# Two attention blocks on 8 cores: layer 0's context order, the norms' constant, and y's offset product are rearranged

## The diff under test

The context products of layer 0's first head are finished before most of the second head's. The constant of the norms is added by VectorE to each channel's variance, except in x's first half and in the last norm's second half. The offset product of y is split by output half: the first stays between y's halves, the second stands behind y in the place of three warming products. The group average of y's first half stands behind the third block, no longer inside it, and that of the second half one tile sooner. VectorE adds y's bias half by half, and GpSimd makes `out_base` later.

```diff
-            attention(1, range(NT - 2))
-            for h in range(CH):
-                attention(h, range(NT - 2, NT)).then_inc(att_mm, 1)
+            attention(1, range(2))
+            attention(0, range(NT - 2, NT)).then_inc(att_mm, 1)
+            attention(1, range(2, NT)).then_inc(att_mm, 1)
...
-            def y_offset():
-
-                pe.wait_ge(m_raw_ready, CH)
-                for oh in range(CH):
-                    for c in range(CH):
-                        mm = pe.matmul(y_bias_ps(oh), lhsT=m_raw[:, c, tile(oh)], rhs=gn_off[:, X, c:c + 1], start=c == 0, stop=c == CH - 1)
+            def y_offset(oh):
+
+                pe.wait_ge(m_raw_ready, oh + 1)
+                for c in range(CH):
+                    mm = pe.matmul(y_bias_ps(oh), lhsT=m_raw[:, c, tile(oh)], rhs=gn_off[:, X, c:c + 1], start=c == 0, stop=c == CH - 1)
                 mm.then_inc(y_bias_mm, 1)

             pe.wait_ge(avg_yo_ready, 1)
             y_block(0, 0)
             y_block(0, 1)
-            y_offset()
-            average_eps(Y, 0)
-            y_block(1, 0, between=lambda: group_average(Y, 0))
+            y_offset(0)
+            y_block(1, 0)
+            group_average(Y, 0)
             y_block(1, 1)
-            keep_awake(Y, WARM_Y)
+            y_offset(1)
...
             pe.wait_ge(y_ready, CH * NJ)
-            average_eps(Y, 1)
-            for t in range(2):
-                kv(0, t, 0)
+            kv(0, 0, 0)
             group_average(Y, 1)
-            for t in range(2, NT - 2):
+            for t in range(1, NT - 2):
                 kv(0, t, 0)
...
-            average_eps(O, 0)
...
             def moments(s, c):
...
                 if s != X:
                     dve.tensor_tensor(mean, mean, bias(s, c), ALU.add).then_inc(gn_stats[s][c], 1)
-                    dve.wait_ge(gn_stats[s][c], NJ + 2)
+                if (s, c) != (X, 0):
+                    dve.tensor_scalar(var, var, EPS, None, ALU.add).then_inc(gn_stats[s][c], 1)
+                dve.wait_ge(gn_stats[s][c], moment_steps(s, c))
...
+            def y_bias_out(h):
+
+                dve.wait_ge(y_bias_mm, h + 1)
+                dve.tensor_tensor(y_bias[:, h:h + 1], y_bias_ps(h), col(V_B0, h), ALU.add).then_inc(y_bias_ready, 1)
+
             for j in range(NJ):
                 y_statistics(0, j)
-            dve.wait_ge(y_bias_mm, 1)
-            dve.tensor_tensor(y_bias[:, :], psum[:, 7, 0:CH], vecs[:, V_B0, :], ALU.add).then_inc(y_bias_ready, 1)
+            y_bias_out(0)
             aggregate(Y, 0)
...
             normalise(Y, 0, 0, yn, ys, yn_ready)
+            y_bias_out(1)
             y_low(0, 0)
```

More of the change, by code:

```diff
@@ L161, in two_attention_blocks @@
         MEAN, SQUARE, NEG_MEAN = range(3)
-        WARM_STATS, WARM_Y = 4, 3
+        WARM_STATS = 4
         WIDE_STATS, WIDE_X = 3, 4
         EARLY = NT - 2
-        warm_ps = {X: psum[:, 0, 0:P], Y: psum[:, 5, 0:P]}
+        warm_ps = psum[:, 0, 0:P]
         wide_ps = psum[:, 1, :]
@@ L234, in _, with average_eps @@
         def _(pe):
-            def average_eps(s, c):
-                matrix = avg[GROUP_X if s == X else GROUP_YO]
-                pe.matmul(gn_ps[s, c], lhsT=matrix[:, :], rhs=eps_cols[:, :], start=True, stop=False)
+            def average_eps():
+                pe.matmul(gn_ps[X, 0], lhsT=avg[GROUP_X][:, :], rhs=eps_cols[:, :], start=True, stop=False)
             def group_average(s, c):
@@ L243, in group_average, with keep_awake @@
                 pe.wait_ge(gn_moments[s][c], 2)
-                pe.matmul(gn_ps[s, c], lhsT=matrix[:, :], rhs=gn_chan[:, s, c, :], start=False, stop=True).then_inc(gn_grouped[s][c], 1)
-            def keep_awake(s, times):
+                pe.matmul(gn_ps[s, c], lhsT=matrix[:, :], rhs=gn_chan[:, s, c, :], start=(s, c) != (X, 0), stop=True).then_inc(gn_grouped[s][c], 1)
+            def keep_awake(times):
                 for _ in range(times):
-                    pe.matmul(warm_ps[s], lhsT=avg[GROUP_X][:, :], rhs=avg[GROUP_X][:, :], start=True, stop=True)
+                    pe.matmul(warm_ps, lhsT=avg[GROUP_X][:, :], rhs=avg[GROUP_X][:, :], start=True, stop=True)
             def keep_awake_wide(times):
@@ L337, in _ @@
             pe.wait_ge(eps_ready, 2)
-            average_eps(X, 0)
-            keep_awake(X, WARM_STATS)
+            average_eps()
+            keep_awake(WARM_STATS)
             pe.wait_ge(x_hi_ready[0][0], 1)
@@ L346, in _ @@
             pe.wait_ge(gn_ready[X][0], 2)
-            average_eps(X, 1)
             group_average(X, 1)
@@ L421, in y, with y_block @@
                 return mm
-            def y_block(h, j, between=None):
+            def y_block(h, j):
                 y(h, j, m_hi, x_hi, True, False)
                 y(h, j, m_hi, x_lo, False, False)
-                if between is not None:
-                    between()
                 y(h, j, m_lo, x_hi, False, True).then_inc(y_mm, 1)
-            def y_offset():
-                pe.wait_ge(m_raw_ready, CH)
-                for oh in range(CH):
-                    for c in range(CH):
-                        mm = pe.matmul(y_bias_ps(oh), lhsT=m_raw[:, c, tile(oh)], rhs=gn_off[:, X, c:c + 1], start=c == 0, stop=c == CH - 1)
+            def y_offset(oh):
+                pe.wait_ge(m_raw_ready, oh + 1)
+                for c in range(CH):
+                    mm = pe.matmul(y_bias_ps(oh), lhsT=m_raw[:, c, tile(oh)], rhs=gn_off[:, X, c:c + 1], start=c == 0, stop=c == CH - 1)
                 mm.then_inc(y_bias_mm, 1)
@@ L451, in q1_first_half @@
                     for h in range(CH):
+                        if h == CH - 1 and j == NJ - 1:
+                            pe.wait_ge(y_bias_ready, CH)
                         for w in (w1_hi, w1_lo):
@@ L590, in bias, with moment_steps @@
                 return y_bias[:, c:c + 1] if s == Y else col(V_BO, c)
+            def moment_steps(s, c):
+                return NJ + 1 + (s != X) + ((s, c) != (X, 0))
             def moments(s, c):
@@ L743, in _ @@
             aggregate(Y, 1)
+            dve.wait_ge(y_bias_ready, CH)
             moments(Y, 1)
@@ L1060, in _ @@
             rstd(Y, 0)
-            pool.wait_ge(y_bias_ready, 1)
-            pool.tensor_tensor(out_base[:, :], y_bias[:, :], vecs[:, V_GB + O, :], ALU.add).then_inc(out_base_ready, 1)
             pool.wait_ge(yn_hi_ready[1], 1)
@@ L1066, in _ @@
             rstd(Y, 1)
+            pool.wait_ge(y_bias_ready, CH)
+            pool.tensor_tensor(out_base[:, :], y_bias[:, :], vecs[:, V_GB + O, :], ALU.add).then_inc(out_base_ready, 1)
             def y_base(h, j):
```

## The computation

```
# layer 0: 32 groups in the norm
xn = group_norm32(x);            q, k, v = split(W_qkv @ xn)
k  = softmax(k, over positions); att = k @ v.T per head
y  = x + W_proj @ (att.T @ q) + b_proj
# layer 1: 8 groups in both norms
yn = group_norm8(y);             q, k, v = split(W1_qkv @ yn)
q  = softmax(q, over positions); k = softmax(k, over a head's channels)
o  = W_out @ ((k @ v.T).T @ q) + b_out
result = y + group_norm8(o)
```

## Where the time went without the edit

| | before |
|---|---|
| median of 3 runs | 76.38 us (75.87 to 77.21) |
| profiled execution's own time | 76.45 us |
| its span on the slowest core, number 3 | 74.6 us (all cores: 71.8 to 74.6) |
| mean granted TensorE clock of that core | 0.953 |
| TensorE products busy | 63.0 us, 84% of the span |
| VectorE busy | 46.7 us, 63% |
| ScalarE busy | 32.7 us, 44% |
| GpSimd busy | 29.2 us, 39% |

### Profiler output for the unedited kernel

The page is one execution under the profiler, slowest core; times in us unless marked ns, Lnnn a source line. Parts: engine busy times, 40 slices in busy tenths (PEclk is TensorE's granted clock), DMA queues, the critical chain, the costliest instruction groups (busy, mean ns, idle before and its releaser), DMA issues.

```text
span 74.6 us, 1647 instructions; the slowest of 8 cores (71.8 to 74.6 us)
## 1 busy us (share of the span) xinstructions
PE 63.0 (84%) x649; PEld 52.8 (71%) x649; DVE 46.7 (63%) x123; ACT 32.7 (44%) x64; POOL 29.2 (39%) x47
## 2 busy tenths in 40 slices
PE   0792789999999998999999999999999799996000
PEld 0780467898799985889788799899998365885000
DVE  0035699335993322475599439599899794498960
ACT  3423061040597902354156108059995722049610
POOL 6460206089200396000034220693978399203200
PEclk9999955999999999999999999999999999999955
DMA  0999899500000000000000000000000000000275
GB/s 5 280 209 186 167 284 351 209 0 0 0 9 0 0 9 0 0 0 9 4 0 0 0 0 0 0 0 0 0 0 9 4 0 9 0 0 0 86 280 197
DMA packets 2167, 4.30 MB, mean 58 GB/s; under 512 B 368, under 2 KB 368, under 8 KB 2160
## 3 DMA queue, kind: packets, MB, share of 16 engines
q1 hardware_dynamic: 1872, 3.93, 18.5%
q10 hardware_dynamic: 288, 0.27, 1.1%
HBM read 3.15 MB, written 1.05 MB: 56 GB/s over the span
## 4 chain that ended last, share of the span: by engine, by line
PE 72%; DVE 11%; DMA 7%; issue 2%; POOL 2%; DVEq 1%; ACT 1%; SPq 0%
PE psum L477 16%; PE psum L256 10%; PE psum L419 8%; PE psum L303 8%; DMA xs<-x 7%; PE psum L369 5%; PE psum L498 4%; DVE gn_raw L582 4%; PE psum L395 3%; PE psum L376 3%; PE psum L453 3%; PE psum L466 2%; PE psum L331 2%; DVE result L842 2%; PE psum L502 2%
## 5 line engine op out<-in xcount | busy, mean ns | idle before, releaser
L1022 POOL TENSOR_TENSOR gn_rstd<-gn_var,half_neg 128x1 f32<-128x1 f32 x6 | 3.3, 557 | 21.2 <-DVE gn_var L604 15.8
L477 PE MATMUL psum<-w_hi,yn_hi 128*128 128x256 f32 x32 | 9.4, 294 | 0.0
L477 PE MATMUL psum<-w_hi,yn_lo 128*128 128x256 f32 x32 | 9.0, 282 | 0.0
L477 PE MATMUL psum<-w_lo,yn_hi 128*128 128x256 f32 x32 | 9.0, 281 | 0.0
L1069 POOL TENSOR_SCALAR xs<-ys,out_base 128x512 f32<-128x512 f32 x4 | 6.8, 1698 | 3.1 <-issue 3.1
L582 DVE BATCH_NORM_STATS2 gn_raw<-xs 128x6 f32<-128x512 f32 x4 | 2.7, 688 | 5.8 <-DMA xs<-x 5.8
L477 PEld LDWEIGHTS psum<-w_hi,yn_hi 128*128 128x128 f32 x32 | 6.0, 188 | 0.2
L477 PEld LDWEIGHTS psum<-w_lo,yn_hi 128*128 128x128 f32 x32 | 6.1, 190 | 0.0
L1059 POOL TENSOR_TENSOR w_lo<-w,w_hi 128x768 fp32r<-128x768 f32 x2 | 3.6, 1816 | 6.3 <-ACT w_hi L902 6.3
L582 DVE BATCH_NORM_STATS2 gn_raw<-psum 128x6 f32<-128x512 f32 x7 | 4.9, 697 | 1.8 <-PE psum L419 1.0
L477 PEld LDWEIGHTS psum<-w_hi,yn_lo 128*128 128x128 f32 x32 | 6.0, 188 | 0.0
(11 more groups left out here) (157 smaller groups left out, 177.3 us busy)
## 6 DMA issues: line engine op xcount, KB each, us to landing
xs<-x SPq DMA_DIRECT2D x4, 256.0 KB, 5.4
w<-w_qkv SPq DMA_DIRECT2D x1, 768.0 KB, 9.3
out<-result SPq DMA_DIRECT2D x3, 256.0 KB, 2.1
w<-w_kv SPq DMA_DIRECT2D x2, 256.0 KB, 6.5
w0q<-w_q SPq DMA_DIRECT2D x1, 256.0 KB, 8.4
p<-w_proj SPq DMA_DIRECT2D x1, 256.0 KB, 8.1
wo<-w_out SPq DMA_DIRECT2D x1, 256.0 KB, 9.1
out<-result ACTq DMA_DIRECT2D x1, 256.0 KB, 2.1
```

The source lines that it names most:

```text
L477: mm = pe.matmul(kv_bank(g, t), lhsT=y_part[:, c, tile(t)], rhs=w_part[:, c, g * KV:(g + 1) * KV], start=c == 0 and t % 2 == 0 and y_part ...
L1022: pool.tensor_tensor(gn_rstd[:, s, c:c + 1], gn_var[:, s, c:c + 1], half_neg[:, :], ALU.pow).then_inc(gn_rstd_ready[s][c], 1)
```

## Measured

Change in run time: -1.0%.

| | before | after |
|---|---|---|
| median of 4 runs | 76.24 us (75.87 to 77.21) | 75.47 us (75.12 to 76.38) |
| ratio | | 0.990, 95% interval 0.985 to 0.995 |
| profiled execution: own time / longest span | 76.45 / 74.6 us | 75.12 / 73.1 us |
| TensorE products busy | 63.0 us | 61.4 us |
| VectorE busy | 46.7 us | 46.9 us |

A forecast was written before the change was run, and what follows sets the result against it. TensorE was taken to bound the kernel's middle, with the other engines on the chain only around the norms. The terms -0.15 - 0.12 - 0.12 + 0.1 gave about -0.3 us; with something for the offset split, 76.0 us, range 75.1 to 77.1.

The forecast's parts named there:

- the context order: Layer 0: a TensorE wait of about 0.1 us ahead of the query products can go, last value tiles about 0.15 us late; counted nothing.
- y's second half: The constant's product falls out of y's second half, where TensorE is full: 0.12 us saved.
- The path around y is VectorE's: Around y: TensorE sheds about 0.6 us of work off the path, and stands idle for about 0.3 us after y's third block.
- the third block's sooner statistics: Norm of y: the third block's statistics, which held up the scale, come sooner, worth about 0.15 us at the q products' start.
- VectorE's moments would not move: Around y: the group average waits 0.38 us for these moments, which follow the unmoved statistics of y's second bank.
- One more VectorE step of about 0.1 us: Around y: the moments follow the second bank's statistics with one added VectorE step of 0.1 us.
- the half offset product fills the idle time: Around y: the second half of the offset product, about 0.5 us, fills the idle time that the warming products (0.67 us) filled.
- The last norm: The constant's product lay hidden there and the chain is VectorE's, with steps of about 0.15 us: 0.1 us added.
- x's second half: The constant's product falls out of x's second half, where TensorE is full: 0.12 us saved.
- The rival: Around y: idle gaps and one-column products halve the granted clock over 3.7 us, costing some 1.8 us, 77.9 us; over 2% slower: 0.08.

## Review

### Why the prediction was right within its range, with half the gain

The kernel takes 75.47 us instead of 76.24 us (ratio 0.990), a gain of 0.76 us. The prediction was 76.0 us, within 75.1 to 77.1 us; against the 76.38 us of before that it knew, that is a gain of about 0.4 us. The time lies inside the range, but the sum behind it holds several misses, and the 0.35 us of the context order were not in it.

The main cause of the gain is the sum of two changes. The new order of layer 0's context products takes away a wait of TensorE for VectorE: from the first context product to the first query product it takes 2.20 us instead of 2.55 us. With the order alone the traces get 0.33 us shorter from the first value product to the end, and with the order undone this stretch gets 0.27 us longer again. The split of y's offset product, with the group averages moved and the warming products gone, is worth more by itself: done alone, it gives 0.36 us ahead of the q products and 0.14 us in y's second half. The constant on VectorE takes most of the 0.36 us back: done alone, it costs 0.23 us ahead of the q products and saves as much with its missing products behind them.

- **The context order was counted as nothing; this step failed.** The prediction set a wait of 0.1 us that would go against a new one of 0.15 us for the last value tiles. TensorE's idle time ahead of the query products is 0.13 us on the core that the prediction read, and 0.30 us on four others; with the 0.07 us by which a product without a wait starts ahead of its predecessor's end, it costs 0.2 to 0.4 us. The new wait doesn't exist: the trace's "x128" counts two passes for each product, and at 2.2 us for all of them the 32 products that now stand ahead of the last value tiles (8 tiles of 4) take 64 of the 128 passes, 1.1 us, while VectorE has copied the tiles 0.8 us after the first product. With one pass for each product it would be 0.55 us, too early for the tiles; that this was the slip is inferred, not on record.
- **"The path around y is VectorE's" was right, and so was the worth of the third block's sooner statistics.** From the variance step to the first write of yn_hi it takes 1.44 us instead of 1.56 us, close to the 0.15 us that had been forecast. TensorE does stand idle ahead of the group average, for 0.28 us where about 0.3 us had been forecast. But yn_hi is begun 7.02 us behind y's first product, against 7.01 us before: the norm came no sooner in all, because two things were not foreseen.
- **That VectorE's moments would not move was wrong.** VectorE's bias step had waited for the end of the whole offset product, and not only for the statistics of y's second bank. With half of the product the aggregate comes 0.12 us sooner (3.82 instead of 3.94 us behind y's first product).
- **One more VectorE step of about 0.1 us had been counted; a longer pause came with it.** The step itself adds 0.07 us. VectorE's bias step now starts 0.43 us later behind the aggregate than the usual 0.10 us, in the place of a pause of 0.25 us further back. With six one-element memsets at the head of VectorE's program, and no other change, the pause is gone, and the stretch from y to the q products is 7.28 us instead of 7.71 us. That kernel's ratio to before is 0.987 (0.983 to 0.991).
- **The 0.10 us that the q products do start sooner come from the warming products.** The prediction held that the half offset product fills the idle time that they filled. It fills less, and TensorE now idles 0.32 us ahead of the first q product. The warming products had run past the moment when yn_hi was ready: the first q product stood 0.80 us behind the start of VectorE's yn_hi step, and stands 0.69 us behind it now, also with the split alone.
- **y's second half was under-counted.** 0.12 us for the constant's product had been set down. The two stretches there shrink by 0.17 and 0.22 us: about 0.14 us for the product ahead of the keys and values, 0.14 us from the group average one tile sooner (seen with the split alone, where TensorE is no longer held up for that half's scale and offset), 0.09 us more with the constant alone.
- **The last norm costs 0.03 us and not 0.1 us.** VectorE starts the added step 0.07 us behind the bias step, in its shadow.
- **x's second half gives the forecast 0.12 us on no core.** On the cores where TensorE is the last to arrive, the product left out is worth 0.22 us; where VectorE's moments are last, the added step makes the group average, and with it the first value product, 0.25 us later. In the median of the eight cores the time from the first key product to the first value product is 3.72 us before and 3.71 us after.
- **The rival, a fall of the granted clock around y, did not come about.** On all 8 cores of every kernel profiled here the granted clock is 1.00 from the first value product to 62 us, with the warming products or without.

### What to carry to other kernels

When two small results go through another engine and back, finish the first one early and let the second one's rest hide the first's way: that took away a wait worth 0.2 to 0.4 us for no cost, and a count of passes, not of products, says whether an input would come too late. A step moved from TensorE to VectorE is priced by the chain it joins, not by its length: a step of 0.15 us cost 0.03 us in the last norm, 0.07 us in the norm of y's first half (and 0.16 us more as it shifted a pause), and 0.25 us in x's second half where VectorE was last. A small product whose halves are needed at different times is worth splitting: VectorE had waited for a half that it did not need yet, and the norm came 0.12 us sooner without it. After any change to an engine's program, look for an idle time without a releaser ("issue") or one between two steps of the same engine that is longer than in its neighbours; if a few idle instructions ahead of it make it go away, it belongs to the place and not to the work.

### What the runs showed of the hardware

VectorE pauses at one place in its instruction stream, whatever instruction comes to it: 0.25 us ahead of the last moment step in the kernel before, 0.25 us one instruction further forward with one memset, 0.43 us more than usual ahead of the bias step in the kernel after (0.42 us with the constant alone), the same on all 8 cores of a kernel, and none on the path with six memsets. The profile names it "issue" in one case and the engine's own predecessor in the others. Counted in the trace together with those of VectorE's waits that it records, the paused step is the 60th record of VectorE in each of the seven kernels without the six memsets, on every core.

A transfer of instructions goes with it. In the same seven kernels and on all their cores, a packet of 8 KB on DMA queue 14 begins 0.63 to 0.96 us behind the start of the paused step. With the six memsets it begins 3.3 to 3.6 us ahead of the bias step; VectorE's steps there stand no further apart than they do without the memsets.

The Trainium skill, "Advanced Engine Details and Errata", section "ISA Cache", says that an engine's instructions are kept in lines of 16 KB, or 256 instructions. This case's page agrees with the size on one queue of instruction transfers, number 8 (0.08 MB in 5 packets, 16 KB each), and not on the other, number 14, whose 2 packets are of 8 KB. That the pause is the passage from one block of instructions to the next fits the transfer behind it, but it was not shown; VectorE has only 123 busy instructions in the kernel before, and no run counted those that the page leaves out.
